# The end of a two-layer gated transformer block: norms and feed-forward products partly inside the last attention loop

## What was changed

The norms of layer 1 go by batch (2 tiles) in place of by half (4 tiles). For batches 0 to 2, VectorE takes the norm of Y, the scale, shift and gate, and the norm of X in five steps of the following batch, behind `l2`, `l5` or `l8` of its order (`finish_rows`), with the logarithm and the exponential of the variances on ScalarE behind `h9`. In the last step, TensorE turns the six finished tiles and takes two of the three chunks of gate and up products of the first four tiles, with Silu on ScalarE and the product on VectorE. Behind the loop come the last batch's rows, with the reciprocal root from an integer guess and three Newton rounds on VectorE (`guess`) in place of ScalarE's square root, and the rest of the products in groups of 4, 2 and 2 tiles. Each group has its own store. The buffers of the tail move to tensors that are free by then.

```diff
@@ -62,6 +62,7 @@
 F0, FC0 = 512, 4
 F1, FC1 = 384, 3
 MAGIC = 1.5 * 2.0 ** 23
+ROOT_BITS = 1597463007.0
 TWO_PI_HI = 6.28125
 TWO_PI_LO = 2 * np.pi - 6.28125
 PI_DOWN = 3.1415925
@@ -273,7 +274,8 @@
         s_dv2 = sem("dve_chain")
         s_th, s_ths = sem("theta_reduced"), sem("theta_sin")
         s_wf = sem("int_weights_float")
-        s_g, s_gs, s_ht = sem("gate_up_ready"), sem("silu_ready"), sem("h_ready")
+        s_g, s_gs, s_ht, s_fx = (sem(n) for n in (
+            "gate_up_ready", "silu_ready", "h_ready", "x_finished"))
 
         s_raw, s_wst, s_wkl = sem("context_loaded"), sem("l1_weights_loaded"), sem("k_weights_loaded")
         s_wk, s_bv, s_bo, s_bq = (sem(n) for n in (
@@ -298,6 +300,23 @@
 
         block = stack.enter_context(nc.Block())
 
+        GROUPS1 = (range(0, 4), range(4, 6), range(6, 8))
+        PARTS1 = [(g, c) for g in range(len(GROUPS1)) for c in range(FC1)]
+        HT = [wvraw[:, :, :].rearrange("p g c -> p (g c)"), woraw[:, :, :].rearrange("p g c -> p (g c)"),
+              RAW[:, 0:ROWS]]
+        SIL = wi[:, 0:2 * 512].bitcast(F32).rearrange("p (u n) -> p u n", u=2)
+        FREED1 = [0, 0, 1, 2, 2, 3, 3, 4, 5]
+
+        def cols1(g):
+            return slice(GROUPS1[g][0] * P, (GROUPS1[g][-1] + 1) * P)
+
+        def gate_up(n):
+
+            if n < FC1:
+                return PS[:, 2 * (n % 2), :], PS[:, 2 * (n % 2) + 1, :]
+            bank = (2, 3, 0, 1, 2, 3)[n - FC1]
+            return PS[:, bank, 0:QT * P], PS[:, bank, QT * P:2 * QT * P]
+
         def outside(engine):
 
             engine.wait_ge(s_flag, 1)
@@ -371,7 +390,8 @@
                 sel[:, 0:GH].rearrange("p (h o) -> p h o", o=1).to_broadcast([P, GH, P]), ALU.mult)
 
         HALVES = (range(0, NT // 2), range(NT // 2, NT))
-        LN_TILES = [range(NT), *HALVES, *HALVES, HALVES[0], HALVES[0], HALVES[1], HALVES[1]]
+        LN_TILES = [range(NT), *HALVES, *HALVES,
+                    *(range(QT * (k // 2), QT * (k // 2 + 1)) for k in range(2 * B))]
         LN_BEFORE = [sum(len(ts) for ts in LN_TILES[:k]) for k in range(len(LN_TILES) + 1)]
 
         def ln_moments(v, k, src):
@@ -501,11 +521,11 @@
                     load_turned(b + 1)
                 if i >= 0 and p == PAIRS - 2 and b + 1 < B:
                     load_natural(b + 1)
-            for half, ts in enumerate(HALVES):
-                sp.wait_ge(s_x0, NT * 3 + len(ts) * (half + 1))
+            for g, ts in enumerate(GROUPS1):
+                sp.wait_ge(s_fx, g + 1)
                 sp.dma_start(out.rearrange("(t p) d -> p t d", p=P)[:, ts[0]:ts[-1] + 1, :],
                              X[:, ts[0]:ts[-1] + 1, :]).then_inc(s_out, 16)
-            sp.wait_ge(s_out, 16 * 2)
+            sp.wait_ge(s_out, 16 * len(GROUPS1))
 
 
         @block.gpsimd
@@ -1042,6 +1062,41 @@
             second(FC0)
             second(FC0 + 1)
 
+            def turn_group(g, bank):
+                if g == 0:
+                    pe.wait_ge(s_e, 2 * UNITS * IT)
+                pe.wait_ge(s_xn, LN_BEFORE[7 + 2 * (GROUPS1[g][-1] // QT)])
+                for t in GROUPS1[g]:
+                    last = pe.transpose(PS[:, bank, (t - GROUPS1[g][0]) * P:(t - GROUPS1[g][0] + 1) * P],
+                                        XN[:, t, :], ident[:, :])
+                last.then_inc(s_tp, 1)
+
+            def first1(n):
+
+                g, c = PARTS1[n]
+                pe.wait_ge(s_wf, FC1)
+                pe.wait_ge(s_xnt, 7 + max(g, 1))
+                if FREED1[n]:
+                    pe.wait_ge(s_ht, FREED1[n])
+                gate_out, up_out = gate_up(n)
+                pe.matmul(gate_out, wf[:, c * P:(c + 1) * P], XNT[:, cols1(g)], start=True, stop=True)
+                pe.matmul(up_out, wf[:, F1 + c * P:F1 + (c + 1) * P], XNT[:, cols1(g)],
+                          start=True, stop=True).then_inc(s_g, 1)
+
+            def second1(n):
+
+                g, c = PARTS1[n]
+                pe.wait_ge(s_ht, n + 1)
+                first = GROUPS1[g][0]
+                for t in GROUPS1[g]:
+                    last = pe.matmul(PS[:, 4 + g, (t - first) * P:(t - first + 1) * P],
+                                     HT[c][:, t * P:(t + 1) * P],
+                                     wf[:, 2 * F1 + c * P:2 * F1 + (c + 1) * P],
+                                     start=(c == 0 and t == first), stop=(c == FC1 - 1),
+                                     skip_group_check=True)
+                if c == FC1 - 1:
+                    last.then_inc(s_fy, 1)
+
             def next_keys(j, c):
                 if c == 0:
                     pe.wait_ge(s_qe, j + 1)
@@ -1077,43 +1132,33 @@
                         if i == -1 and name == "s3":
                             transpose_tensor(pe, 1, 4, 6)
                             pe.wait_ge(s_bo, 1)
+                        if i == IT - 1 and name == "h1":
+                            turn_group(0, 0)
+                            turn_group(1, 2)
+                        if i == IT - 1 and name in ("h4", "h8"):
+                            first1(int(name == "h8"))
 
             for i in range(-2, IT):
                 step(i)
             project_out(IT - 1)
 
 
-            transpose_tensor(pe, 0, 6, 6)
-            pe.wait_ge(s_wf, FC1)
-
...
+            first1(2)
+            first1(3)
+            first1(4)
+            second1(0)
+            second1(1)
+            turn_group(2, 7)
+            second1(2)
+            first1(5)
+            second1(3)
+            first1(6)
+            second1(4)
+            first1(7)
+            second1(5)
+            first1(8)
+            for n in range(6, 9):
+                second1(n)
 
 
         @block.scalar
@@ -1381,22 +1426,35 @@
                             ln_log(4)
                         if i == -1 and name == "e3":
                             transpose_scalar(a, 2, 1, 6)
-
-            for i in range(-2, IT):
-                step(i)
-            ln_scalar(a, 5)
-            store_pair(IT - 1)
-            ln_scalar(a, 6)
-            transpose_scalar(a, 3, 0, 6)
-            ln_scalar(a, 7)
-            ln_scalar(a, 8)
-            for n in range(2 * FC1):
-                if n == 2:
-                    transpose_scalar(a, 3, 1, 7)
+                        if i == IT - 1 and name == "h3":
+                            store_group(0, 0)
+                            store_group(1, 2)
+                        if i == IT - 1 and name in ("h6", "h10"):
+                            silus(int(name == "h10"))
+                        if i > PAIRS and i % PAIRS in (1, 4) and name == "h9":
+                            ln_log(3 + 2 * (i // PAIRS) + i % PAIRS // 4)
+
+            def store_group(g, bank):
+                a.wait_ge(s_tp, 7 + g)
+                a.activation(XNT[:, cols1(g)], PS[:, bank, 0:len(GROUPS1[g]) * P], ACT.Copy)\
+                    .then_inc(s_xnt, 1)
+
+            def silus(n):
+                g, c = PARTS1[n]
                 a.wait_ge(s_g, n + 1)
                 if n >= 2:
                     a.wait_ge(s_ht, n - 1)
-                a.activation(ff[:, n % 2, 0, :], PS[:, n % 2, :], ACT.Silu).then_inc(s_gs, 1)
+                a.activation(SIL[:, n % 2, 0:len(GROUPS1[g]) * P], gate_up(n)[0], ACT.Silu).then_inc(s_gs, 1)
+
+            for i in range(-2, IT):
+                step(i)
+            store_pair(IT - 1)
+            silus(2)
+            silus(3)
+            silus(4)
+            store_group(2, 7)
+            for n in range(5, 9):
+                silus(n)
 
 
         @block.vector
@@ -1803,6 +1861,27 @@
                 cols = slice(F1 * c, F1 * (c + 1))
                 v.tensor_scalar(wf[:, cols], wi[:, cols], 1.0 / 127.0, None, ALU.mult).then_inc(s_wf, 1)
 
+            def finish_rows(b, phase, slot):
+
+                if phase == 1 and slot == "l2":
+                    rows_moments(b)
+                elif phase == 2 and slot == "l2":
+                    ln_refine(5 + 2 * b)
+                elif phase == 2 and slot == "l5":
+                    ln_normed(v, 5 + 2 * b, Y, Y)
+                elif phase == 3 and slot == "l2":
+                    scaled(b)
+                elif phase == 3 and slot == "l5":
+                    shifted(b)
+                elif phase == 3 and slot == "l8":
+                    gated(b)
+                elif phase == 4 and slot == "l2":
+                    gated_moments(b)
+                elif phase == 5 and slot == "l2":
+                    ln_refine(6 + 2 * b)
+                elif phase == 5 and slot == "l5":
+                    ln_normed(v, 6 + 2 * b, X, XN)
+
             def find_max(j, u):
                 m = UNITS * j + u
                 for half in range(2):
@@ -1868,51 +1947,91 @@
                             ln_normed(v, 4, X, XN)
                         if i == -1 and name == "m3":
                             out_bias()
+                        if i == IT - 1 and name in ("l7", "l11"):
+                            products(int(name == "l11"))
```

(90 more changed lines are left out.)

## The computation

```python
x = x + tanh(g_xattn[0]) * L0_xattn(layernorm(x), ctx, indices)   # x: (4, 256, 128), ctx: (4, 1601, 128)
x = x + tanh(g_ffn[0]) * L0_ffn(layernorm(x))                     # 128 -> 512 -> 128
x = x + tanh(g_xattn[1]) * L1_xattn(layernorm(x), ctx, ctx)
x = x + tanh(g_ffn[1]) * L1_ffn(layernorm(x))

def L1_xattn(query, key, value):          # 16 heads of 64
    scores = q @ k.T / 8
    out = softmax(scores) @ v
    out = out @ Wo + bo + query
    mu, var = mean(out), var(out)         # over the 128 features
    return (out - mu) * rsqrt(var + 1e-5) * ln_gamma + ln_beta

def L1_ffn(x):                            # weights: int32 / 127, hidden 384
    h = silu(x @ w_gate.T) * (x @ w_up.T)
    return h @ w_down.T
```

## Baseline

| | |
|---|---|
| time, median of 3 executions | 1032.23 us (1030.15 to 1036.67) |
| profiled execution, own time | 1036.72 us |
| its span in the trace | 1034.9 us |
| TensorE busy | 970.6 us (94%) |
| VectorE busy | 753.9 us (73%) |
| ScalarE busy | 716.0 us (69%) |
| chain that ended last | TensorE 82%, VectorE 9%, ScalarE 5% |

### One profiled run, no edit

How to read it: one execution, slowest core, us unless ns; L and a number is a source line. 1 busy time by engine, 2 the same in 40 slices (tenths; PEclk the granted TensorE clock), 3 DMA queues, 4 the chain that set the end, 5 groups by cost and what they waited for, 6 DMA issues and landing times.

```text
span 1034.9 us, 19091 instructions
## 1 busy us (share of the span) xinstructions
PE 970.6 (94%) x6617; PEld 784.0 (76%) x6617; DVE 753.9 (73%) x1640; ACT 716.0 (69%) x1555; POOL 336.0 (32%) x476
## 2 busy tenths in 40 slices
PE   6898885679999999999999999999999999999977
PEld 3576663468888888888888888888888888888754
DVE  8877876657777777776777777777777777777774
ACT  4678696656777777677777777777777777767642
POOL 3313111352223343633335353222353533232000
PEclk9878898699999999999999999999999999999998
DMA  5000003221221112113111221121112112211000
GB/s 127 2 2 1 2 2 116 65 54 43 55 74 43 43 44 76 43 43 88 46 43 43 60 76 43 47 81 43 43 43 77 43 43 49 53 43 44 17 1 20
DMA packets 32899, 48.63 MB, mean 47 GB/s; under 512 B 5920, under 2 KB 26912, under 8 KB 32800
## 3 DMA queue, kind: packets, MB, share of 16 engines
q1 hardware_dynamic: 32800, 47.37, 17.5%
HBM read 12.10 MB, written 0.52 MB: 12 GB/s over the span
## 4 chain that ended last, share of the span: by engine, by line
PE 82%; DVE 9%; ACT 5%; issue 3%; DMA 1%; SPq 0%; POOL 0%; DVEq 0%; ACTq 0%; POOLq 0%
PE PS L1006 19%; PE PS L989 11%; PE PS L1018 10%; PE PS L1026 9%; PE PS L1019 9%; PE PS L991 4%; PE PS L1035 3%; PE PS L919 2%; PE PS L921 2%; PE PS L920 2%; PE PS L655 2%; ACT P L1169 2%; PE PS L730 2%; PE PS L966 1%; PE PS L717 1%
## 5 line engine op out<-in xcount | busy, mean ns | idle before, releaser
L1826 DVE TENSOR_TENSOR PL<-PS,PH 123x512 fp32r<-123x512 f32 (+1 forms) x416 | 283.9, 690 | 187.4 <-ACT PH L1350 184.6
L1350 ACT ACTIVATE PH<-PS 123x512 fp32r<-123x512 f32 (+1 forms) x416 | 245.9, 600 | 213.7 <-PE PS L1006 213.7
L1006 PEld LDWEIGHTS PS<-ident,PU 128*123 128x123 f32 (+1 forms) x1664 | 236.5, 185 | 53.4 <-issue 23.9
L1006 PE MATMUL PS<-ident,PU 128*123 128x128 f32 (+1 forms) x1664 | 260.6, 279 | 2.1 <-ACT PU L1340 1.0
L1814 DVE TENSOR_REDUCE negpart<-PS 128x1 f32<-128x804 f32 x256 | 242.0, 987 | 12.1 <-PE PS L991 10.7
L1340 ACT ACTIVATE PU<-PS,negmax 128x804 f32<-128x804 f32 (+1 forms) x256 | 234.9, 927 | 13.4 <-DVE negmax L1817 13.3
L1026 PE MATMUL PS<-PL,CNH 123*128 123x512 f32 (+1 forms) x416 | 192.2, 462 | 0.0
L989 PE MATMUL PS<-KN,QN 64*128 64x402 f32 x768 | 175.2, 361 | 3.3 <-DMA QX<-QN 1.8
L991 PE MATMUL PS<-KX,QX 64*128 64x402 f32 x768 | 174.4, 360 | 0.0
L1018 PE MATMUL PS<-PH,CNH 123*128 123x512 f32 (+1 forms) x416 | 169.9, 408 | 0.3 <-ACT OS L1356 0.3
L989 PEld LDWEIGHTS PS<-KN,QN 64*128 64x128 f32 x768 | 131.9, 186 | 45.7 <-issue 36.8
(11 more groups left out here) (182 smaller groups left out, 1230.6 us busy)
## 6 DMA issues: line engine op xcount, KB each, us to landing
KX<-KN SPq DMA_DIRECT2D x128, 201.0 KB, 3.1
QX<-QN SPq DMA_DIRECT2D x64, 128.0 KB, 2.3
RAW<-in_ctxN SPq DMA_DIRECT2D x4, 832.0 KB, 4.7
RAW<-in_ctxT SPq DMA_DIRECT2D x4, 804.0 KB, 4.6
AT<-in_keys SPq DMA_DIRECT2D x2, 256.0 KB, 3.5
X<-in_x SPq DMA_DIRECT2D x1, 512.0 KB, 5.0
W<-in_w SPq DMA_DIRECT2D x2, 256.0 KB, 4.3
wkraw<-in_wk SPq DMA_DIRECT2D x1, 512.0 KB, 4.2
```

What stands on the lines that cost most here:

```text
L1006: last = pe.transpose(PS[0:m, 4 + n % 2, u * P:(u + 1) * P], PU[:, i % 2, u, kt * TK:kt * TK + m], ident[:, :])
L1350: a.activation(PH[0:m, n % 2, :], PS[0:m, 4 + n % 2, :], ACT.Copy).then_inc(s_ph, 1)
L1826: v.tensor_tensor(PL[0:m, n % 2, :], PS[0:m, 4 + n % 2, :], PH[0:m, n % 2, :].bitcast(F32), ALU.subtract).then_inc(s_pl, 1)
```

## Expected

TensorE was taken to bound layer 1's loop. A tail 11.6 us shorter and a loop ending about 3 us later summed to about 8.5 us less: 1023.5 us, range 1018 to 1029.

## Measured

Run time stayed within half a per cent, down by 0.34%.

The median is 1028.95 us (1024.42 to 1033.37) against 1032.23 us before, 17 executions of each: a ratio of 0.9966, 95% interval 0.9955 to 0.9978, so 3.5 us less (2.3 to 4.6); the two medians alone differ by 3.3 us. The forecast was 8.7 us less.

A forecast was written before the change was run, and what follows sets the result against it.

The forecast's parts named there:

- TensorE bounds the loop: Layer 1's loop: TensorE sets the pace, having waited 0.7 us in all from 450 to 985 us.
- the norms and gates of finished batches are free there: Inserts of 24 loop steps: pieces of 0.6 to 1.2 us fit VectorE's 1.6 us holes, costing about nothing.
- The rival: Loop: late VectorE inserts delay the low probabilities 0.75 us in 27 places, 20 us in all, 1044 us; chance of slower 0.06.
- The six transposes in the last step: Loop's last step: six transposes on TensorE, the bounding engine, add 0.7 us at full clock.
- The moments that left the step: Loop's last step: the four-tile norm that opened it goes, giving some 0.6 us back.
- The two chunks in the last step: Loop's last step: two chunks of gate and up products at 0.43 us a matmul add 1.7 us on TensorE.
- The load of the Silu table and other delays in the last step: Loop's last step: 1.28 us table load on ScalarE, a third hidden, costs 1 us; other delays add 0.3.
- The chain of the last batch behind the loop: New tail: copy, projection and add 3.1 us, two norms 7.0 together, three gate operations 1.2.
- Turning, storing and the last products: New tail: turning and storing 0.9 us, then products of the last groups 7.3 us, taken at half clock.
- the forecast's 2.5 us for the clock: Tail's last products: taken at half clock as TensorE idles some 6 us ahead; full clock would take 2.5 us less.
- The store behind the last add: End of the new tail: the final store takes 2.7 us.
- 11.6: Tail: forecast saving in us, from 33.8 us in the old tail to about 22 in the new.

## Looking back

### Why the kernel gained 3.5 us, and not the 8.7 forecast

The main cause: the new tail, from the loop's last product to the end, is 9.3 us shorter (33.8 to 24.5 us), but the loop's last step is 5.3 us longer (15.98 to 21.31), because two chunks of float32 gate and up matmuls, with their Silu, were put into a step that TensorE bounds. Each of these matmuls costs 0.86 us, twice the price in the forecast. They were taken out of a tail in which TensorE then stands idle for 4.8 us. With the two chunks behind the loop and all else kept, the kernel took 1022.2 us, 9.7 us less than before (1031.9 us beside it): the last step fell to 16.3 us, and the tail, with the chunks' work in it, fell too, by 0.6 us.

Point by point, each step of the forecast with what was measured:

- TensorE bounds the loop, and the norms and gates of finished batches are free there: right. VectorE did 13.7 us more in the 31 steps ahead of the last, which took 752.5 us against 753.3; TensorE waited 0.7 us between 450 us and the last step, as before. The rival, by which the inserts would hold up the low parts of the exponentials and cost 20 us, did not happen: no wait of TensorE there was over 0.4 us.
- The six transposes in the last step, 0.7 us: right, 0.66 us. The moments that left the step were to give back 0.6 us; by difference it was about 0.4, as with the chunks behind the loop the step took 16.27 us against 15.98 before.
- The two chunks in the last step at 0.43 us a matmul, 1.7 us: wrong, and this is the step that failed. A row of 0.86 us with x2 in the trace of before was read as two matmuls; it was the two records of one float32 matmul. A matmul of 512 columns takes 0.86 us at full clock, the chunks 3.4 us. With the two up matmuls of the chunks left out, the last step fell by 1.71 us, 0.86 for each.
- The load of the Silu table and other delays in the last step, 1.0 and 0.3 us: near, 1.6 us. With the chunks' Silu and product moved behind the loop and their matmuls left in it, the last step was 19.71 us in place of 21.31. So the step grew by 0.7 + 3.4 + 1.6 - 0.4 = 5.3 us, and not by 3.
- The chain of the last batch behind the loop, 11.3 us: right, 11.8. Copy, projection and add took 3.1 us, the two norms 7.2 (forecast 7.0), with 1.96 us for each guess of ten small operations; the gate took 1.5 us (1.2).
- Turning, storing and the last products, 8.2 us: too low, 10.4 us. With the chunks behind the loop it took 8.8 us at a clock of 1.00, so about 1.6 us of it is the clock; the stretch has a mean clock of 0.80, at half until about 1014.5 and full behind that. That TensorE would idle ahead of it and fall to half clock was right; that it stays there to the end was not, and so the forecast's 2.5 us for the clock hid a part of the misreading. That is luck. It also varies: with the two up matmuls left out, behind the same wait of 4.8 us, the tail had a mean clock of 0.93 in place of 0.86 and was 0.4 us shorter.
- The store behind the last add, 2.7 us: 2.3.

So the sum was out by 2.3 us in the last step and by 2.3 in the tail. Of the first, 1.7 us is the price of a float32 matmul, and the run without the two up matmuls shows it. Of the second, 2.2 us stand in turning, storing and the last products, and that the same misreading is their cause is argued, as the forecast does not say how it counted them. An estimate from the rows at full clock speaks for it: the stretch holds 8 gate and up calls of 0.43 us (256 columns) and 16 calls of the down product of 0.22 us, 7.0 us in all; with each x2 read as two calls it would be 3.5 us, or 7.0 at half clock, near the 7.3 forecast for the products. 11.6 less 2.3 is the tail's 9.3, and 9.3 less 5.3 is 4.0 us, within the interval of the measured gain, 2.3 to 4.6. The median of 1028.95 us lies at the very edge of the forecast range, 1018 to 1029 us: the width of the range covers it, and the sum does not.

The Trainium skill, "FP8 and Floating Point Precision", section TensorE Precision Notes, says that true FP32 takes four passes through the array. The traces come near that: 0.86 us for a float32 matmul of 512 columns, in two records of 0.43, against 0.23 us from start to start for an fp32r one of the same width in the loop, a ratio of 3.7.

The Trainium skill, "TensorE: Matmul & The Clock Gate", section What's actually happening, describes a gate with two levels, 1.2 and 2.4 GHz, set by how busy the engine has been. The traces show both levels: eight records of the down product took 1.98 us at a granted clock of 0.50 behind a 4.8 us gap, and, with the chunks in that gap, 1.16 us at a clock of 1.00.

Left open: why the stretch ahead of the loop varies between 224.8 and 231.8 us from execution to execution. These 7.0 us are twice the whole effect, so the one pair of profiles shows a gain of 11.8 us where 17 executions of each kernel show 3.5. A kernel without the inserts in the loop was not run; that they are free rests on the steps of the two traces. Nor were the parts of the new tail (batches in place of halves, `guess`, the three stores) run one by one, so what each gives of the 9.3 us is not known.

### What to carry to other kernels

Moving work ahead of a tail paid here where it went to an engine with holes; on the engine that bounds the stage it cost its full length (1.71 us for two matmuls of 0.86), and as the tail had a hole on that engine, it was better off behind. Before pricing a matmul from a row, count the calls in the source against the number behind the x: a float32 matmul leaves two records here. When a change moves several things at once, price each against the stage it lands in, for here the change without its two chunks was worth 9.7 us, and with them 3.5.

### What the runs showed of the hardware

- Filling a gap kept the clock up: with two chunks in the place of a 4.8 us wait, TensorE's mean clock from the loop's end to the span's end was 0.99 in place of 0.86, and the same last products took 1.6 us less. Behind a wait of 2.1 us that remained in that tail the granted clock was 1.00.
- A float32 matmul of 512 columns left two records and took 0.86 us at full clock; an fp32r one of the same width took 0.23 us from start to start.
- The load of the Silu table took 1.28 us, and the Silu began 0.01 us behind it.
